# Layer 3's sums on a core's own half, with scans whose place in the buffer comes from a register, and work reordered across four queues of an eight-core kernel

## The chip, the cores and the metric

The kernel runs on the 8 cores of one Trainium2 chip (trn2). Each core computes one half of the tokens of one of four batch elements; no core sends anything to another. The metric is the device time in microseconds of the slowest core, as the median of several runs. The profile is one execution, shown for the slowest core.

## The reference, cut to what matters

The input is `x` (4 x 256 tokens x 256 channels) and a side input `fside` of the same shape. Four residual layers follow. Each takes its gate from a bidirectional recurrence over the 256 tokens, of which only the weights `w`, `u` differ from layer to layer:

```python
kf = fside; vf = fside
ek = exp(min(kf, 30)); ekv = ek * vf
nf, df = forward scans of ekv, ek     # a = a * decay + ekv_t
nb, db = backward scans of ekv, ek
euk = exp(min(u + kf, 30))
num = nf + nb - ekv + euk * vf
den = df + db - ek + euk
out = sigmoid(r) * num / max(den, 1e-8) * (0.8 + 0.2 * tf)

x = x + L0_attn(cond(x, fside, fside, ...))      # layer 0: softmax attention, 16 heads
x = x + L0_ffn(cond(x, fside, fside, ...))       # layer 1: top-2 of 8 experts
x = x + L1_attn(cond(x, fside, fside, ...))      # layer 2: RWKV, 32 heads
x = x + L1_ffn(cond(x, fside, fside, ...))       # layer 3: fp8 matmul
```

The numerator and denominator of a layer don't depend on `x`; only `r` does. So the recurrences can be computed long before their layer.

## The kernel before, in words

Everything is held with channels on the 128 partitions, in two halves (`NB` = 2), and 256 tokens along the free dimension. A pair of cores shares a batch element. Both cores compute layers 0 to 2 for all 256 tokens, as attention and the recurrences need them; in the RWKV output and in layer 3 each has only its own 128 tokens (`OWN`), which begin at 0 or 128. The program is the same on all cores, so the start is a number in memory (`offset`), which VectorE loads into a register (`own`, L1106) and uses in addresses.

The order of the work is written out by hand, one list for each engine, with semaphores between them. What matters here:

- **The scans** (`scan`, L871): `tensor_tensor_scan` on VectorE, 128x256 forward (L877) and 128x255 backward (L875), four of each for a layer (numerator m = 0 and denominator m = 1, two channel halves). They write `fwd` and `bwd`, of which layers of even and of odd number each have a half. Layer 1's scans end at 22 us, layer 2's run from 33 to 40 us, layer 3's are scattered: one ahead of `z1` (L1030), one and the backward pair of the denominator ahead of `z2` (L1111, L1112), the numerator's between the masked RWKV scores (L1175 to L1183).
- **The sums** (`layer_sum`, L320, `layer_recs`, L333): GpSimd adds forward and backward, adds the own key's term, and multiplies with the reciprocal that ScalarE makes from the denominator by a logarithm and an exponential. For layer 2 VectorE sums the denominator itself (L1006 to L1009), GpSimd the numerator. Each such GpSimd operation is 128x512, for layer 3 too, though only 128x256 of its result is used (L1204). `quotient` (L1012) on VectorE makes the Newton step from both products.
- **The own keys** (`add_u`, L885, on VectorE, `own_keys`, L416, on ScalarE, `own_values`, L316, on GpSimd): min(u + k, 30), its exponential, and that times the value.
- **Attention of layer 0**: TensorE computes scores (L538), VectorE takes row maxima (L969, L977), TensorE turns them (L595), VectorE adds them to the queries (`q_heads`, L984), TensorE computes the transposed scores, ScalarE takes exponentials (`probs`, L436), TensorE multiplies with the values (L612, L619), turns (L629), VectorE normalises (`znrm`, L1021 to L1023), TensorE turns back (L636), and the output projection (L683) follows, with ScalarE's sigmoid (L473).
- **Layer 1**: VectorE multiplies gate and quotient (`z1`, L1034); TensorE computes router logits (L700); then a chain of small VectorE instructions picks two experts and builds block-diagonal weights `bd` (L1046 to L1098). TensorE applies the first (L716), ScalarE the GELU in two instructions of 128x512 (L485), TensorE the second (L721), VectorE and ScalarE add the bias (L1108, L489), TensorE multiplies with `w3` (L727), ScalarE takes the sigmoid (L492).
- **Layer 2**: VectorE makes `z2` (L1121) and the four token-shifted mixes (`mix`, L1115; `mixr`, `mixk`, `mixv`, `mixg`), masks the scores (L1166), makes `state` (L1179), and the normalised output (L1195 to L1201). The weights of `v` are centred by head beforehand: `wvm` (mean, L1038, L1039) and `wvc` (L1040). `wbf` (L1101, L1103) is the fp8 weight of layer 3 turned into bf16.
- **SP's queue** issues the loads in their order of need; GpSimd's queue issues the two transfers that add the own tokens' weight to `wmask` (L352), behind its sums for layer 1.

The waits ahead of the two outputs of a step are few; a helper `link` makes an engine wait for the end of its own instruction just issued.

## Time and profile before

| | |
|---|---|
| median of 3 runs | 89.77 us (89.62 to 89.82) |
| the profiled execution | 89.82 us |
| its span, slowest core | 88.0 us (all cores: 87.3 to 88.0) |
| VectorE busy | 75.2 us, 85% of the span |
| TensorE busy | 71.9 us, 82% |
| ScalarE busy | 48.9 us, 56% |
| GpSimd busy | 32.5 us, 37% |
| mean granted TensorE clock of that core | 0.987 |
| share of the chain that ended last | VectorE 56%, TensorE 16%, ScalarE 13% |

The span runs from the first to the last instruction of a core; 1.82 us of the execution's time lie outside it. The chain that ended last is followed back from the last instruction, at each step to what released it. In the lists of single instructions, a duration begins when the engine takes the instruction up, some 0.09 us before its predecessor has left it, so durations of neighbours overlap a little. "idle before" names what ended the wait. Lines of GpSimd are called POOL, of VectorE DVE, of ScalarE ACT, of TensorE PE; DVEq is VectorE's sequencer.

### The profile page before, as it was taken

The page shows a single profiled execution, that of the slowest core. Times are in us where ns is not written, and L with a number is a line of the kernel's source. Part 1 is how long each engine was busy: PE and PEld are TensorE (multiplying, and loading weights), DVE is VectorE, ACT ScalarE, POOL GpSimd, SP SyncE. Part 2 cuts the span into 40 slices and gives each one's busy share as a digit, 9 for nine tenths or more (in the row PEclk, how much of TensorE's full clock was granted, in tenths as well). Part 3 has the DMA queues.
Part 4 walks back from the last instruction along what each step waited for, and adds up shares of the span by engine and source line. Part 5 has one row for each costly group of instructions (what it writes and reads, how often), then busy time and mean ns, then how long its engine had stood idle before and what let it go on. Part 6 is the DMA issues. An engine that isn't in the chain of part 4 may idle for free.

```text
span 88.0 us, 1620 instructions; the slowest of 8 cores (87.3 to 88.0 us)
## 1 busy us (share of the span) xinstructions
PE 71.9 (82%) x597; PEld 48.3 (55%) x598; DVE 75.2 (85%) x178; ACT 48.9 (56%) x111; POOL 32.5 (37%) x34
## 2 busy tenths in 40 slices
PE   5945986999996899998988997999999959977110
PEld 1312743685564445668653671774987849867010
DVE  0089999999999959999989799699999999975870
ACT  2344177599999959987890039752120391419200
POOL 7100000000999999305996000000079602991000
PEclk9999999999999999999999999999999999999995
DMA  0569999999940000499993000000000000000001
GB/s 9 174 102 212 252 244 371 290 336 292 364 143 0 0 0 0 60 179 216 216 223 67 7 0 0 0 0 0 0 0 0 0 0 7 0 0 0 4 7 60
DMA packets 2314, 8.44 MB, mean 96 GB/s; under 512 B 386, under 2 KB 1154, under 8 KB 1794
## 3 DMA queue, kind: packets, MB, share of 16 engines
q1 hardware_dynamic: 1730, 6.10, 23.5%
q0 software_dynamic: 288, 2.10, 12.1%
q10 hardware_dynamic: 288, 0.14, 0.6%
q8 instruction: 5, 0.08, 0.4%
q14 instruction: 3, 0.02, 0.1%
HBM read 8.20 MB, written 0.13 MB: 95 GB/s over the span
## 4 chain that ended last, share of the span: by engine, by line
DVE 56%; PE 16%; ACT 13%; issue 7%; DMA 4%; DVEq 1%
DVE fwd L877 7%; DVE bwd L875 6%; ACT probs L436 4%; DMA small<-in_small 4%; DVE row_max L969 4%; DVE eu L887 4%; PE bank L807 3%; ACT L381 3%; DVE z L1034 3%; DVE probs L1116 3%; DVE row_max L977 3%; DVE zaug L1116 2%; PE bank L612 2%; DVE rest L1143 1%; ACT wmask L387 1%
## 5 line engine op out<-in xcount | busy, mean ns | idle before, releaser
L318 POOL TENSOR_TENSOR eu<-eu,fk 128x512 f32<-128x512 f32 x3 | 3.8, 1268 | 36.2 <-DVE bwd L875 19.6
L877 DVE TENSOR_TENSOR_SCAN fwd<-numbers,seq 128x256 f32<-128x256 f32 x16 | 12.6, 808 | 0.0
L387 ACT ACTIVATE wmask<-consts,numbers 128x128 f32<-128x128 f32 x32 | 9.9, 392 | 0.8 <-DVE numbers L948 0.8
L875 DVE TENSOR_TENSOR_SCAN bwd<-seq,numbers 128x255 f32<-128x255 f32 x16 | 10.2, 665 | 0.0
L324 POOL TENSOR_TENSOR fwd<-fwd,bwd 128x512 f32<-128x512 f32 x5 | 6.4, 1277 | 9.2 <-DVE bwd L875 9.2
L381 ACT ACT_TABLE_LOAD x6 | 7.7, 1283 | 1.7 <-PEq L1301 1.6
L545 PE MATMUL bank<-still 128*128 128x512 bf16 x23 | 6.6, 448 | 1.1 <-POOL still L306 1.1
L532 PE MATMUL bank<-consts_bf 128*128 128x512 bf16 x24 | 6.7, 381 | 0.6 <-DVE q_heads L984 0.4
L326 POOL TENSOR_TENSOR eu<-eu,fwd 128x512 f32<-128x512 f32 x5 | 6.9, 1379 | 0.4
L436 ACT ACTIVATE probs<-bank 128x1024 f32<-128x1024 f32 x6 | 5.8, 1022 | 0.9 <-PE bank L538 0.9
L545 PEld LDWEIGHTS bank<-still 128*128 128x128 bf16 x24 | 2.6, 112 | 4.6 <-issue 1.7
L1166 DVE TENSOR_TENSOR probs<-bank,wmask 128x1024 f32<-128x1024 f32 x4 | 4.8, 1210 | 0.0
L969 DVE TENSOR_REDUCE row_max<-bank 128x4 f32<-128x1024 f32 x4 | 4.8, 1208 | 0.0
L770 PE MATMUL bank<-rest,q_heads 32*128 32x128 f32 x64 | 4.6, 283 | 0.0
L770 PEld LDWEIGHTS bank<-rest,q_heads 32*128 32x128 f32 x64 | 3.9, 186 | 1.0 <-issue 0.7
L532 PEld LDWEIGHTS bank<-consts_bf 128*128 128x128 bf16 x24 | 2.2, 97 | 3.9 <-DVE q_heads L984 1.5
L338 POOL TENSOR_TENSOR eu<-eu,rec 128x512 f32<-128x512 f32 x3 | 4.0, 1342 | 0.4
L579 PE MATMUL bank<-z,weights 128*128 128x256 f32 x16 | 3.9, 386 | 0.2 <-DVE z L942 0.2
L892 DVE TENSOR_SCALAR numbers<-small 128x8 f32<-128x8 f32 x1 | 0.2, 171 | 4.3 <-DMA small<-in_small 4.3
L887 DVE TENSOR_SCALAR eu<-fk,small 128x256 f32<-128x256 f32 x8 | 3.7, 503 | 0.0
L479 ACT ACTIVATE sgp<-below 128x8 f32<-128x8 f32 x1 | 0.2, 208 | 6.0 <-DVE below L1069 6.0
L538 PE MATMUL bank<-q_heads,k_heads 32*128 32x256 f32 (+1 forms) x64 | 3.5, 341 | 0.0
(215 smaller groups left out, 179.2 us busy)
## 6 DMA issues: line engine op xcount, KB each, us to landing
switch<-in_switch SPq DMA_DIRECT2D x1, 2048.0 KB, 15.3
wmask<-in_own POOLq DMA_DIRECT2D x2, 1024.0 KB, 11.5
weights<-in_weights SPq DMA_DIRECT2D x1, 1280.0 KB, 18.1
weights<-in_weights SPq DMA_DIRECT2D x1, 768.0 KB, 7.1
weights<-in_weights SPq DMA_DIRECT2D x1, 512.0 KB, 9.9
consts<-in_consts SPq DMA_DIRECT2D x1, 345.0 KB, 8.1
fk<-in_fside SPq DMA_DIRECT2D x1, 256.0 KB, 3.4
x<-in_x SPq DMA_DIRECT2D x1, 256.0 KB, 3.6
```

Source lines behind the costliest of these rows:

```text
L324: link(G.tensor_tensor(f[:, m], f[:, m], bwd[:, l % 2, m], ALU.add))
L326: ins = G.tensor_tensor(eu[:, l, m], eu[:, l, m], f[:, m], ALU.add)
L381: A.add_instruction(mybir.InstLoadActFuncSet(name=nc.get_next_instruction_name(), act_func_set_id=which))
L387: A.activation(wmask[:, h], const("negd"), ACT.Exp, scale=lam[:, h:h + 1]).then_inc(s["wmask"], 1)
L436: A.activation(probs[:, 2 * u + rp], pair(base + 2 * rp)[:].rearrange("p (b n) -> p b n", b=2), ACT.Exp, scale=D0 ** -0.5).then_inc(s["pro ...
L532: mm(four(base + g, n), identb, mask[kind].unsqueeze(1).to_broadcast([P, 512 // n, n]), start=True, stop=False)
L545: mm(bk(at), still[:, 0:P], still[:], start=True, stop=True)
L770: last = mm(pair((4, 0)[n % 2])[:, 512 * rr + e * P:512 * rr + (e + 1) * P], kown[rows, kb], rm[rows, kb, e], start=True, stop=True, tile_ ...
L875: return V.tensor_tensor_scan(bwd[:, l % 2, m, k, 0:T - 1][:, ::-1], seq[:, m, k, 1:T][:, ::-1], decay.to_broadcast([P, T - 1]), 0.0, ALU. ...
L877: return V.tensor_tensor_scan(fwd[:, l % 2, m, k], decay.to_broadcast([P, T]), seq[:, m, k], 0.0, ALU.mult, ALU.add)
L887: last = V.tensor_scalar(eu[:, l, 0, k], fk[:, k], col(U_COL[l] + k), 30.0, ALU.add, ALU.min)
L969: V.reduce_max(wide_max(kb, rp), pair(base + 2 * rp)[:].rearrange("p (g e t) -> p g e t", g=2, e=2), axis=X).then_inc(s["max_done"], 1)
```

## The change

Layer 3's forward and backward scans still run over all 256 tokens, but write into buffers of 384 columns, at a place that depends on the register, so that the core's own 128 tokens always lie at the same columns. Sums, reciprocal, products and the quotient of layer 3 are then done on these alone (128x256), at fixed addresses; their own keys come from a new input `fown` (128 KB, the core's half of `fside`). For that the register is loaded earlier (behind the own keys of layer 3, ahead of the second row maxima), and `offset` comes by ScalarE's queue. A small memset restores the zero column of the shifted backward buffer.

Other parts of the diff: layer 2's numerator is summed and multiplied by VectorE (three operations ahead of `z1`), so GpSimd keeps one product of layer 2. The denominator's two forward scans of layer 3 both stand behind `z1`; the mean `wvm` moves ahead of the second `q_heads`, and `wvc` behind the experts' bias. `gain` moves behind the first two scans. The gates go into the block-diagonal weights in one `scalar_tensor_tensor` each, and the bias sum gets them in two operations. The GELU is done in four instructions of 128x256, and TensorE's first expert product in four of 256 columns; the second writes to banks 0 and 1. The `wbf` pair moves into the loop of the normalised output.

```diff
-        fwd = sb("fwd", [P, 2, 2, NB, T])
-        bwd = sb("bwd", [P, 2, 2, NB, T])
+        fwd_even, bwd_even = (sb(n, [P, 2, NB, T]) for n in ("fwd_even", "bwd_even"))
+        fwd_odd, bwd_odd = (sb(n, [P, 2, NB, T + OWN]) for n in ("fwd_odd", "bwd_odd"))
+        fwds = fwd_even[:], fwd_odd[:, :, :, 0:T]
+        bwds = bwd_even[:], bwd_odd[:, :, :, 0:T]
+        fown = sb("fown", [P, NB, OWN])
...
+        own_sum, own_back = fwd_odd[:, :, :, OWN:T], bwd_odd[:, :, :, OWN - 1:T - 1][:, :, :, ::-1]
...
+            sp.dma_start(fown[:], d["fown"]).then_inc(s["in_fown"], 16)
             sp.dma_start(wall[:, 3:5], d["weights"][:, 3:5]).then_inc(s["in_o0"], 16)
...
             layer_sum(1, 0)
+            pool.wait_ge(s["num_sum1"], 1)
+            G.memset(bwd_odd[:, :, :, OWN - 1:OWN], 0.0).then_inc(s["own_padded"], 1)
             layer_recs(1)
             own_values(2)
...
-            layer_sum(2, 0)
-            layer_recs(2)
+            pool.wait_ge(s["eukv"], 3)
+            pool.wait_ge(s["rec"], 2)
+            G.tensor_tensor(eu[:, 2, 1], fwds[0][:, 1], rec[:, 2], ALU.mult).then_inc(s["rec_used"], 1)
...
             pool.wait_ge(s["rm"], 1)
-            own_values(3)
-            layer_sum(3, 1)
-            layer_sum(3, 0)
-            layer_recs(3)
+            pool.wait_ge(s["in_fown"], 16)
+            pool.wait_ge(s["euk"], 4)
+            G.tensor_tensor(own_eukv[:], own_euk[:], fown[:], ALU.mult).then_inc(s["eukv"], 1)
+            pool.wait_ge(s["eukv"], 4)
+            pool.wait_ge(s["scan_done"], SCANS_DONE[3, 1])
+            link(G.tensor_tensor(own_sum[:, 1], own_sum[:, 1], own_back[:, 1], ALU.add))
+            link(G.tensor_tensor(own_euk[:], own_euk[:], own_sum[:, 1], ALU.add))
+            G.tensor_scalar(own_euk[:], own_euk[:], 1e-8, None, ALU.max).then_inc(s["den_max3"], 1)
...
-            for k in range(TOPK):
-                act.wait_ge(s["h_full"], k + 1)
-                A.activation(gel[:, k], bk(4 + k), ACT.Gelu, bias=ew[:, k, DH:DH + 1]).then_inc(s["gel"], 1)
+            for kb in range(NB):
+                for k in range(TOPK):
+                    act.wait_ge(s["h_full"], 2 * kb + k + 1)
+                    A.activation(gel[:, k, kb * T:(kb + 1) * T], bk(4 + 2 * kb + k)[:, 0:T], ACT.Gelu,
+                                 bias=ew[:, k, DH:DH + 1]).then_inc(s["gel"], 1)
...
+                f = fwds[l % 2][:, m, k] if l < 3 else fwd_odd[:, m, k, bass.ds(OWN - own, T)]
+                b = bwds[l % 2][:, m, k, 0:T - 1][:, ::-1] if l < 3 else bwd_odd[:, m, k, bass.ds(own, T - 1)]
...
             take(1)
-            add_u(3)
+            dve.wait_ge(s["in_fown"], 16)
+            for k in range(NB):
+                last = V.tensor_scalar(own_eukv[:, k], fown[:, k], col(U_COL[3] + k), 30.0, ALU.add, ALU.min)
+            last.then_inc(s["u_added"], 1)
+            dve.wait_ge(s["in_offset"], 16)
+            own = dve.value_load(offset[0:1, 0:1], min_val=0, max_val=OWN)
             dve.wait_ge(s["s_full"], 2)
...
             max_into_q(0)
             take(1)
+            dve.wait_ge(s["in_rwkv"], 16)
+            link(V.reduce_sum(wvm[:], mat("v1").rearrange("p k (h c) -> p (k h) c", c=D1), axis=X))
+            wvm_ready = step(V.tensor_scalar(wvm[:], wvm[:], 1.0 / D1, None, ALU.mult))
             max_into_q(1)
...
+            quotient(1)
+            link(V.tensor_tensor(fwds[0][:, 0], fwds[0][:, 0], bwds[0][:, 0], ALU.add))
+            dve.wait_ge(s["eukv"], 3)
+            link(V.tensor_tensor(eu[:, 2, 0], eu[:, 2, 0], fwds[0][:, 0], ALU.add))
+            dve.wait_ge(s["rec"], 2)
+            num2 = step(V.tensor_tensor(eu[:, 2, 0], eu[:, 2, 0], rec[:, 2], ALU.mult))
             dve.wait_ge(s["num_sum1"], 1)
             dve.wait_ge(s["den_max1"], 1)
-            quotient(1)
-            scan(3, 1, False, 0)
             dve.wait_ge(s["ratio"], 1)
             for k in range(NB):
                 dve.wait_ge(s["sig"], 1 + k)
                 V.scalar_tensor_tensor(z1[:, k], sig[:, 1, k], gain, ratio[:, 1, k], ALU.mult,
                                        ALU.mult).then_inc(s["z1"], 1)
-            dve.wait_ge(s["in_rwkv"], 16)
-            link(V.reduce_sum(wvm[:], ...
-            link(V.tensor_scalar(wvm[:], wvm[:], 1.0 / D1, None, ALU.mult))
-            V.tensor_tensor(wvc[:] ...
-                            ALU.subtract).then_inc(s["wvc"], 1)
+            dve.wait_ge(s["own_padded"], 1)
+            scans(3, 1, False)
             dve.wait_ge(s["lg_full"], 1)
...
             for k in range(TOPK):
-                last = V.tensor_scalar(ew[:, k, DH + 1:EB], ew[:, k, DH + 1:EB], gate[:, k:k + 1], None, ALU.mult)
-            link(last)
-            for k in range(TOPK):
-                last = V.tensor_tensor(bd[:, 1, k].rearrange("p (h c) -> p h c", h=8),
-                                       outer(ew[:, k, DH + 1:2 * DH + 1], 8), inner(const("bdm"), DH), ALU.mult)
+                last = V.scalar_tensor_tensor(bd[:, 1, k].rearrange("p (h c) -> p h c", h=8),
+                                              outer(ew[:, k, DH + 1:2 * DH + 1], 8), gate[:, k:k + 1],
+                                              inner(const("bdm"), DH), ALU.mult, ALU.mult)
             last.then_inc(s["bd2"], 1)
...
+            after(wvm_ready)
+            V.tensor_tensor(wvc[:].rearrange("p k (h c) -> p (k h) c", c=D1), ...
             dve.wait_ge(s["b2s"], 1)
-            dve.wait_ge(s["w16"], 1)
-            link(V.tensor_scalar(w16[:].bitcast(U16), ...
-            V.tensor_scalar(wbf[:].rearrange("p k o -> p (k o)"), ...
-            dve.wait_ge(s["in_offset"], 16)
-            own = dve.value_load(offset[0:1, 0:1], min_val=0, max_val=OWN)
             dve.wait_ge(s["e_full"], 1)
-            V.tensor_scalar(zF[:, 0], bk(6)[:, 0:T], b2s[:], None, ALU.add).then_inc(s["experts0"], 1)
+            V.tensor_scalar(zF[:, 0], bk(0)[:, 0:T], b2s[:], None, ALU.add).then_inc(s["experts0"], 1)
+            after(num2)
             quotient(2)
             V.tensor_scalar(gam2, col(GAMMA_COL, NB), -0.5, None, ALU.mult)
-            scan(3, 1, False, 1)
             scans(3, 1, True).then_inc(s["scan_done"], 1)
...
+                if k == 0:
+                    dve.wait_ge(s["w16"], 1)
+                    link(V.tensor_scalar(w16[:].bitcast(U16), ...
+                    V.tensor_scalar(wbf[:].rearrange("p k o -> p (k o)"), ...
...
-            V.scalar_tensor_tensor(rat3[:], eu[:, 3, 1, :, bass.ds(own, OWN)], 2.0, eu[:, 3, 0, :, bass.ds(own, OWN)],
+            V.scalar_tensor_tensor(rat3[:], own_euk[:], 2.0, own_eukv[:], ALU.subtract,
```

## Rows read from the trace of the kernel before

**Rows 1.** The page's first line.

```profile
span 88.0 us, 1620 instructions; the slowest of 8 cores (87.3 to 88.0 us)
```

**Rows 2.** The chain that ended last: start us, us, what.

```profile
44.77 2.32 DVE z L1034 x2
...
48.56 0.42 DVE lmask L1046
...
59.12 0.86 DVE k_heads L1121 x2
...
65.19 1.84 DVE probs L1116 x2
...
72.00 0.49 PE bank L800 x2
```

**Rows 3.** The timeline from 40 to 48 us: start us, us, engine, line, form.

```profile
40.65 0.63 ACT L392 ACTIVATE rec<-rec 128x512 f32<-128x512 f32 x1
...
41.97 0.68 DVE L1014 SCALAR_TENSOR_TENSOR ratio<-eu 128x512 f32<-128x512 f32 x1
...
43.91 1.48 POOL L338 TENSOR_TENSOR eu<-eu,rec 128x512 f32<-128x512 f32 x1
...
47.15 1.07 PE L700 MATMUL bank<-switch,z 128*32 128x256 f32 x16 [0.35 <-DVE z L1034]
```

**Rows 4.** The timeline of VectorE and GpSimd at 24 to 26 us.

```profile
24.22 0.56 DVE L887 TENSOR_SCALAR eu<-fk,small 128x256 f32<-128x256 f32 x1
...
24.70 1.43 DVE L887 TENSOR_SCALAR eu<-fk,small 128x256 f32<-128x256 f32 x1
24.71 1.27 POOL L326 TENSOR_TENSOR eu<-eu,fwd 128x512 f32<-128x512 f32 x1
```

**Rows 5.** The timeline at 31 to 38 us, and two lines of 47 us.

```profile
31.49 1.27 POOL L340 TENSOR_TENSOR eu<-eu,rec 128x512 f32<-128x512 f32 x1
...
32.26 0.69 DVE L984 TENSOR_TENSOR q_heads<-q_heads,bank 128x512 f32<-128x512 f32 x1 [1.01 <-PE bank L595]
32.72 1.27 POOL L318 TENSOR_TENSOR eu<-eu,fk 128x512 f32<-128x512 f32 x1
32.87 1.68 DVE L877 TENSOR_TENSOR_SCAN fwd<-numbers,seq 128x256 f32<-128x256 f32 x1
...
33.32 1.15 PE L538 MATMUL bank<-q_heads,k_heads 32*128 32x256 f32 x16
...
34.69 3.86 ACT L436 ACTIVATE probs<-bank 128x1024 f32<-128x1024 f32 x4
...
47.02 0.67 DVE L1038 TENSOR_REDUCE wvm<-weights 128x64 f32<-128x512 f32 x1
47.72 0.20 DVE L1039 TENSOR_SCALAR wvm<-wvm 128x64 f32<-128x64 f32 x1
```

**Rows 6.** Register operations of L1106 (ns min/median/max, first and last start); the timeline's L1204.

```profile
L1106 DVEq TENSOR_LOAD <-offset x1: 547/547/547, 55.4 to 55.4; - x1
L1106 DVEq FUSED_REGOPS  x1: 219/219/219, 56.0 to 56.0; - x1
...
81.16 0.43 DVE L1204 SCALAR_TENSOR_TENSOR sig<-eu 128x256 f32 x1 [0.26 <-issue]
```

**Rows 7.** The timeline from 54 to 59 us.

```profile
54.02 0.37 DVE L1092 TENSOR_SCALAR ew<-ew,gate 128x17 f32<-128x17 f32 x2
...
54.98 1.99 PE L721 MATMUL bank<-probs,bd 128*128 128x256 f32 x8 [0.51 <-DVE bd L1095]
...
58.43 0.91 ACT L492 ACTIVATE sig<-bank,small 128x256 f32<-128x256 f32 x2 [0.89 <-PE bank L727]
```

**Rows 8.** Line L1116, the mixes into `probs`: ns min/median/max, first and last start.

```profile
L1116 DVE SCALAR_TENSOR_TENSOR probs<-probs,small,k_heads x4: 345/500/1351, 60.6 to 65.7; 128x128 f32<-128x128 f32 x4
```

**Rows 9.** The timeline, GpSimd at 65 us and VectorE at 80 us.

```profile
65.57 1.31 POOL L324 TENSOR_TENSOR fwd<-fwd,bwd 128x512 f32<-128x512 f32 x1
...
80.01 0.29 DVE L1197 TENSOR_TENSOR eu<-eu 128x128 f32<-128x128 f32 x1 [1.13 <-ACT eu L514]
```

More of the change, by code:

```diff
@@ L202, in build @@
         rat3 = reuse(sig, 1 * M, "p (k t) -> p k t", n=M, k=NB)
+        own_sum, own_back = fwd_odd[:, :, :, OWN:T], bwd_odd[:, :, :, OWN - 1:T - 1][:, :, :, ::-1]
+        own_eukv, own_euk = (reuse(eu, (3 * 2 + n) * N, "p (k t) -> p k t", n=M, k=NB) for n in range(2))
+        own_rec = reuse(rec, 3 * N, "p (k t) -> p k t", n=M, k=NB)
         x3 = reuse(z0, 0, "p (k t) -> p k t", n=M, k=NB)
@@ L308, in _ @@
             for n in range(2):
-                last = G.memset(bwd[:, n, :, :, T - 1:T], 0.0)
+                last = G.memset(bwds[n][:, :, :, T - 1:T], 0.0)
             last.then_inc(s["bwd_padded"], 1)
@@ L453, in _ @@
             decay_mask(13, 22)
-            own_keys(3)
+            act.wait_ge(s["u_added"], 4)
+            A.activation(own_euk[:], own_eukv[:], ACT.Exp).then_inc(s["euk"], 1)
             act.wait_ge(s["den_max1"], 1)
-            reciprocal(1, eu[:, 1, 1])
+            reciprocal(rec[:, 1], eu[:, 1, 1])
             decay_mask(22, 28)
@@ L465, in _ @@
             act.wait_ge(s["den_max2"], 1)
-            reciprocal(2, fwd[:, 0, 1])
+            reciprocal(rec[:, 2], fwds[0][:, 1])
             for kb in range(NB):
@@ L506, in _ @@
             act.wait_ge(s["den_max3"], 1)
-            reciprocal(3, eu[:, 3, 1])
+            reciprocal(own_rec[:], own_euk[:])
             for kb in range(NB):
@@ L557, in _ @@
                 pe.wait_ge(s["bwd_den0"], k + 1)
-                last = mm(bk(2 * k)[:, 0:T], ident, bwd[:, 0, 1, k], start=False, stop=(k == 1))
+                last = mm(bk(2 * k)[:, 0:T], ident, bwds[0][:, 1, k], start=False, stop=(k == 1))
                 if k == 0:
@@ L714, in _ @@
             pe.wait_ge(s["bd1"], 1)
-            for k in range(TOPK):
-                mm(bk(4 + k), bd[:, 0, k], flat(z1[:]), start=True, stop=True).then_inc(s["h_full"], 1)
+            for kb in range(NB):
+                for k in range(TOPK):
+                    mm(bk(4 + 2 * kb + k)[:, 0:T], bd[:, 0, k], z1[:, kb], start=True, stop=True).then_inc(s["h_full"], 1)
             pe.wait_ge(s["bd2"], 1)
@@ L904, in _ @@
             link(V.tensor_scalar(dec, dw, dfac, None, ALU.mult))
-            V.tensor_scalar(gain, csum, -0.2, -0.8, ALU.mult, ALU.add)
             dve.wait_ge(s["ek"], 1)
@@ L910, in _ @@
             scan(0, 1, True, 0).then_inc(s["bwd_den0"], 1)
+            V.tensor_scalar(gain, csum, -0.2, -0.8, ALU.mult, ALU.add)
             add_u(0)
@@ L1005, in _ @@
             after(step(scans(2, 1, True)))
-            link(V.tensor_tensor(fwd[:, 0, 1], fwd[:, 0, 1], bwd[:, 0, 1], ALU.add))
+            link(V.tensor_tensor(fwds[0][:, 1], fwds[0][:, 1], bwds[0][:, 1], ALU.add))
             dve.wait_ge(s["euk"], 3)
-            link(V.tensor_tensor(fwd[:, 0, 1], eu[:, 2, 1], fwd[:, 0, 1], ALU.add))
-            V.tensor_scalar(fwd[:, 0, 1], fwd[:, 0, 1], 1e-8, None, ALU.max).then_inc(s["den_max2"], 1)
+            link(V.tensor_tensor(fwds[0][:, 1], eu[:, 2, 1], fwds[0][:, 1], ALU.add))
+            V.tensor_scalar(fwds[0][:, 1], fwds[0][:, 1], 1e-8, None, ALU.max).then_inc(s["den_max2"], 1)
             scans(2, 0, False)
-            scans(2, 0, True).then_inc(s["scan_done"], 1)
+            after(step(scans(2, 0, True)))
             def quotient(l):
@@ new lines, in _ @@
+            last.then_inc(s["bd2"], 1)
+            link(V.tensor_scalar(b2s[:], ew[:, 0, EB - 1:EB], gate[:, 0:1], None, ALU.mult))
+            V.scalar_tensor_tensor(b2s[:], ew[:, 1, EB - 1:EB], gate[:, 1:2], b2s[:], ALU.mult,
+                                   ALU.add).then_inc(s["b2s"], 1)
+            after(wvm_ready)
+            V.tensor_tensor(wvc[:].rearrange("p k (h c) -> p (k h) c", c=D1),
+                            mat("v1").rearrange("p k (h c) -> p (k h) c", c=D1), inner(wvm[:], D1),
+                            ALU.subtract).then_inc(s["wvc"], 1)
@@ L1289, in core_arrays @@
     return {"small": np.concatenate([vecs, np.tile(row[None, :], (P, 1)), heads, parity, less], axis=1).astype(np.float32),
+            "fown": by_partition(h["fside_BxSxS_0"][b].T[:, half * OWN:half * OWN + OWN]),
             "offset": np.array([[half * OWN]], np.int32),
```

64 lines of the change are left out of this document (33 added, 31 removed).

## The prediction

> **What bounds the kernel now.** I read the page's head first: a span of 88.0 us on the slowest of eight cores [rows 1]. The profiled execution took 89.82 us, so 1.82 us lie around the span, and it stands 0.05 us above the median of 89.77 us. All sums are against 89.82. Then the chain of waits in order of time: from 6 to 68 us it is nearly always VectorE, with an attention stretch (31 to 44 us) that goes through TensorE and ScalarE; from 72.00 us on it is TensorE and ScalarE [rows 2]. So I ask of each edit whether it shortens VectorE's queue ahead of 72 us. Last the timeline, one instruction at a time, wherever a VectorE instruction took longer than its like: the two `z1` products took 2.32 us, while two of the same kind took 0.86 us at 59.12 [rows 2]. That difference is the main thing to see. At 44.77 us GpSimd was inside `eu<-eu,rec` [rows 3].
>
> **The port.** At 24.70 us a 128x256 `tensor_scalar` took 1.43 us, ending 0.15 us behind a GpSimd `tensor_tensor` of 24.71 + 1.27 = 25.98 us [rows 4]; a scan at 32.87 took 1.68 us, ending at 34.55, 0.56 us behind GpSimd's 32.72 + 1.27 = 33.99 us [rows 5]. Instructions that take one of two operands from PSUM (`q_heads`, 0.69 us at 32.26) ran through the same GpSimd work unhurt [rows 5]. So a VectorE instruction with all operands in SBUF waits for the GpSimd `tensor_tensor` that is under way, then slips in ahead of GpSimd's next one. The prediction is a count of such collisions.
>
> **The change, part by part.**
>
> **24 us.** `add_u(3)`, two 128x256 instructions, becomes two of 128x128. The first waited for an earlier GpSimd sum (0.56 us instead of about 0.35) and will still wait; the second was held to 25.98 [rows 4]. It is now ready some 0.07 us sooner, near 24.64, against GpSimd's 24.71. I take it that GpSimd still wins, as in the row, so VectorE is free at 26.05, a gain of 0.07; the other end is a gain of 0.6 (a rival below). Behind it comes the register load, moved here: TENSOR_LOAD 0.547, FUSED_REGOPS 0.219, an assertion 0.035 [rows 6]. If it starts when the sequencer reaches it (24.65), it is over by 25.5 and hidden below the held instruction; if it waits for the engine to be empty it costs about 0.65. I take zero, as the row's load started at 55.4 [rows 6], and the instruction ahead of it lasted to 55.64; both ends go to the range. `fown` and `offset` have to be there: 128 KB more on SP's queue, and one tiny issue more ahead of ScalarE's first table load. I take both as hidden: what waits for the weights behind `fown` runs at 31 us at the earliest. If that cover were gone, VectorE would stand still at 24 us for as long as the 128 KB are late.
>
> **31 us.** The mean of the weight groups (0.67 recorded, 0.61 from start to start, then 0.20 [rows 5]) moves into VectorE's 1.01 us wait ahead of the second `q_heads` [rows 5]. The reduction fits; the small `tensor_scalar` after it is ready at 31.82, and GpSimd is in 31.49 + 1.27 = 32.76, or 32.85 with the small memset that the change puts ahead. So it ends at 32.9, and `q_heads` starts at 32.93, 0.67 us late. The column scores then end at 33.32 + 1.15 + 0.67 = 35.14 instead of 34.47; ScalarE took them up at 34.8 [rows 5], so the attention chain is 0.35 late. VectorE's own queue: the first scan again waits for the GpSimd product, itself pushed back 0.15 to 0.2. Both ways the normalisation is 0.25 to 0.35 late. This is a loss: **-0.3**.
>
> **42 to 48.6 us.** GpSimd loses three of its layer-2 operations and keeps one product. It starts when ScalarE's reciprocal is done, 40.65 + 0.63 = 41.28 [rows 3], plus 0.35, and lasts 1.27: until 42.9. VectorE has, behind `znrm` (42.25), the quotient, which is held until 42.9 and takes 0.6 net (0.68 recorded [rows 3]); then the three layer-2 numerator operations at 0.62 each with their links; that is 45.35. The sigmoid, for which `z1` waited until 44.77, is there at 45.05. No GpSimd work is left that could hold `z1`: 0.86 us, so it ends at 46.2, against 44.77 + 2.32 = 47.09: **+0.9**, with the 0.3 above already in it. Next VectorE had 1.47 us of weight centring until 48.56 [rows 2]. Now two scans stand there, 2 x 0.59 = 1.2, and the 16 router matmuls after `z1` took 1.07 [rows 3], so both come to 47.4: **+0.25**.
>
> **48.6 to 60 us.** The two gate scalings (0.37 [rows 7]) and their link go, and the two block-diagonal products get a pointer scalar, for which I allow 0.04 us each: `bd2` is 0.3 us earlier. From 54.98 us on TensorE was busy for 2 x 1.99 us up to the sigmoid at 58.43 [rows 7]: it is the bound, so the sigmoid moves by those 0.3 us. The four halves of the GELU feed it in time, and the table load behind them ends at the same distance. The two `wbf` operations and the load leave VectorE's queue, but centring (0.6) and a second bias operation enter; both lie beside matmuls. One scan less stands ahead of `z2`, which started at 59.12 though its first sigmoid was over by 58.9: 0.2 more. **+0.5.**
>
> **60 to 72 us.** The two `mixg` took 1.84 us [rows 2] against some 0.55 for two of their kind alone (345 ns the shortest, 1351 the longest [rows 8]), held by GpSimd's sums, one of them at 65.57 for 1.31 us [rows 9]. These are half as long now: 0.67 by estimate. The first is over before `mixg` is ready (65.19), the second holds it to 65.76, the third holds the second `mixg` to about 66.55: **+0.3**, with 0 and +1.3 as ends. Half-length operations may line up either way.
>
> **Register-addressed scans.** There are eight; their length stays 256, only their place moves. One instruction addressed by a register had 0.26 us of idle time ahead of it [rows 6]; the register-addressed `mixr` from 60.6 us on took the shortest time of their line [rows 8]. On the path are the two before the router mask and the two before `state`. Ends: 0 and 4 x 0.26 = 1.05; I take **-0.1**, near the rows that had none.
>
> **The end.** From `state` on, TensorE goes on without VectorE [rows 2]. The halved sums and reciprocal of layer 3 were not waited for. The `wbf` pair (0.59 with its link) goes into a wait of 1.13 us for ScalarE [rows 9], and GpSimd is through by then. Zero.
>
> Sum: 0.9 + 0.25 + 0.5 + 0.3 - 0.1 = 1.85, so 89.82 - 1.85 = **88.0 us**.
>
> **The rivals.** (a) *The second small `tensor_scalar` gets the port at 24.7 us.* Then the load bounds at 25.5 and the maxima start 0.6 us earlier. The weight mean's second half meets an earlier GpSimd product and costs only 0.2; but the scans after it are held twice (to 32.9 and 34.7), and end at 35.3 instead of 35.13. The reciprocal comes early enough for the product to be over before the quotient; `z1` is bound by the sigmoid and ends at 45.8. That gives 0.4 more: 87.6 us. For it: VectorE's instruction is in its queue before GpSimd's. Against: at 24.70 against 24.71 it lost [rows 4]. In the Trainium skill, "SBUF — State Buffer", section "Who interferes with whom", issue order decides who blocks, which by the recorded starts would give VectorE the port; the time would be the 87.6 us of this case. The row at 24.70 speaks against taking it that literally.
>
> (b) *The register load waits for an empty engine.* The maxima are 0.6 late, the attention chain with them; the numerator work takes up most of that, `z1` ends at 46.4: 88.2 us. For it: the last instruction before the load ended only 0.27 us before the load did. Against: the load's recorded start.
>
> (c) *The gain of 42 us is given back at the port*: one more GpSimd `tensor_tensor` (1.27 [rows 4]) in the way of the small `tensor_scalar`, the scans or the quotient. Then `z1` ends where it did, and 0.25 + 0.5 + 0.3 - 0.1 is left: 88.9 us. For it: three all-SBUF operations that were GpSimd's are now VectorE's. Against: GpSimd has one operation left in that stretch.
>
> (d) *Slower: addressing by register is not prepared while the engine runs.* Price: 0.22 (the longest register operation) + 0.26 (the idle time) = 0.48 per scan [rows 6]. Two before the router mask, two before `state`, and two before `z2` less the 0.5 of slack there: 2.4 us, so 90.4. It decides from 0.46 us per scan on. Against: `mixr` [rows 8].
>
> (e) *Halving does nothing*: the GpSimd operations still hold `mixg` as long, and the ones at the end are waited for by nobody: 88.3.
>
> **Chances.** Forecast 0.40, (a) 0.20, (b) 0.12, (e) 0.08, (c) 0.13, (d) 0.04, and 0.03 for no change. With 87.0 for (a) together with a lucky `mixg`, the range is 87.1 to 89.1. It takes in (c), and leaves out (d). A measurement of this kernel can tell about 0.2% (0.18 us) from no change. Faster 0.93, within 0.2% 0.03, slower 0.04.
>
> **What would show it.** Right: two `z1` products in about 0.9 us, ended near 46.2; nothing of GpSimd's but memsets between 43 and 63 us; the weight mean's `tensor_scalar` recorded at about 1.1 us near 31.8; router mask near 47.4; `mixg` below 1.7 us in sum; idle time before `q_heads` gone. Wrong: the maxima starting at 25.5 (a) or 26.7 (b); idle time marked as issue ahead of scans (d); `z1` still near 47 (c).

## The result, and the profile after

| | before | after |
|---|---|---|
| median of the device time | 89.69 us (4 runs, 89.61 to 89.82) | 88.43 us (4 runs, 87.99 to 88.74) |
| ratio, with its 95% interval | | 0.9853 [0.9811, 0.9894] |
| the profiled execution, and its span on the slowest core | 89.82 us, 88.0 us | 88.17 us, 86.1 us |
| span as the mean over the eight cores, all runs | 87.5 us | 85.8 us |
| VectorE, TensorE, GpSimd busy | 75.2, 71.9, 32.5 us | 73.0, 72.2, 23.5 us |

The kernel is faster, by 1.3 us in the medians of this comparison and by 1.7 in two later ones. The spans differ by 1.75 us. The rest of the difference lies outside the spans, and the last section comes back to it. Medians are of all executions, while ratios and mean spans leave out the few disturbed ones, such as one of 95.06 us with four cores at a clock of 0.85 to 0.86, without which the median of "scans at a fixed place" below is 88.16 us.

The cleanest ruler needs no subtraction of averages. It runs from the landing of the first load (`small`) to the matmuls that use `state`. Behind them the chain goes through TensorE and ScalarE, and at its end through 3.3 us of VectorE's own instructions, which the change leaves alone (81.87 to 85.18 us before, 80.35 to 83.67 after). Before, the landing is at 4.30 us and `state` at 72.00 [rows 2], so 67.70. After, the chain of the slowest core (start us, us, what):

```profile
0.72 3.80 DMA small<-in_small
...
26.00 2.36 DVE row_max L1006 x2
...
45.86 0.47 DVE z L1075
46.37 1.93 PE bank L726 x32
48.31 1.06 PE bank L718 x4
...
54.53 1.99 PE bank L748 x8
56.52 1.78 PE bank L754 x8
58.36 2.32 PE bank L571 x10
60.70 2.05 PE bank L766 x16
62.75 1.85 PE bank L773 x8
64.60 1.09 PE bank L797 x16
...
70.47 0.49 PE bank L827 x2
```

The load lands at 4.52, `state` is there at 70.47: 65.95 us, which is 1.75 less. All eight cores show 65.9 to 66.0, against 67.7 on all eight before. From the router on the chain has changed its engine. Between 46 and 72 us it held 19.9 us of VectorE and 0.4 of TensorE before, and now, up to `state`, most of it is TensorE: ahead of the router's logits and from 54.53 us on. Only the choice of the experts between them (49.7 to 54.5 us, left out above) is still a chain of small VectorE instructions. Times below are of core 0; as its load landed 0.22 us later than the one before, "relative" means that 0.22 is taken off.

**24 us.** The timeline (columns as in [rows 4]):

```profile
24.42 0.69 DVE L1023 TENSOR_SCALAR eu<-fown,small 128x128 f32<-128x128 f32 x2
...
24.76 1.17 PE L564 MATMUL bank<-k_heads,q_heads 32*128 32x128 f32 x32
...
24.91 1.33 POOL L334 TENSOR_TENSOR eu<-eu,fwd_odd 128x512 f32<-128x512 f32 x1
...
26.00 1.23 DVE L1006 TENSOR_REDUCE row_max<-bank 128x8 f32<-128x1024 f32 x1 [0.89 <-PE bank L564]
```

Line by line (ns min/median/max, first and last start):

```profile
L1023 DVE TENSOR_SCALAR eu<-fown,small x2: 274/383/492, 24.4 to 24.8; 128x128 f32<-128x128 f32 x2
...
L1026 DVEq TENSOR_LOAD <-offset x1: 556/556/556, 22.1 to 22.1; - x1
```

The first of the two small `tensor_scalar`s was still held (0.49 us), and both are over by 25.11. The second took 0.27 us, so it began at 24.84, just ahead of GpSimd's sum at 24.91, and was not held. That is the event of rival (a). Its gain did not come: the maxima start at 26.00, and the row says what they waited for, 0.89 us for TensorE's scores. VectorE's wait at the port was standing in front of another wait almost as long. The maxima are 0.3 us earlier (relative), where rival (a) had 0.6. The register load began at 22.1 us, 2.5 us sooner than forecast and while VectorE was still at the maxima ahead of it, and is seen in no wait.

**31 us.**

```profile
31.80 1.27 POOL L347 TENSOR_TENSOR eu<-eu,rec 128x512 f32<-128x512 f32 x1
31.84 1.28 DVE L1038 TENSOR_SCALAR wvm<-wvm 128x64 f32<-128x64 f32 x1
...
33.04 0.68 DVE L1013 TENSOR_TENSOR q_heads<-q_heads,bank 128x512 f32<-128x512 f32 x1
```

An operation of 0.20 us [rows 5] takes 1.28, because GpSimd was ahead of it by 0.04 us. So `q_heads` starts when GpSimd's product ends. It was at 32.26 [rows 5] and is 0.56 late (relative); the normalisation (41.27 instead of 40.58) is 0.47 late. Forecast were 0.67 and "0.25 to 0.35".

**42 to 48 us.**

```profile
42.05 1.26 POOL L368 TENSOR_TENSOR eu<-fwd_even,rec 128x512 f32<-128x512 f32 x1 [5.91 <-ACT rec L414]
...
42.65 1.22 DVE L1051 SCALAR_TENSOR_TENSOR ratio<-eu 128x512 f32<-128x512 f32 x1
...
45.23 0.69 DVE L1069 TENSOR_TENSOR eu<-eu,rec 128x512 f32<-128x512 f32 x1
...
45.84 0.87 DVE L1075 SCALAR_TENSOR_TENSOR z<-sig,numbers,ratio 128x256 f32<-128x256 f32 x2
...
46.37 1.93 PE L726 MATMUL bank<-switch,z 128*32 128x256 f32 x32 [0.30 <-DVE z L1075]
46.63 1.26 DVE L906 TENSOR_TENSOR_SCAN fwd_odd<-numbers,seq 128x256 f32 x2
...
48.38 0.42 DVE L1082 TENSOR_TENSOR lmask<-bank,consts 128x256 f32<-128x256 f32 x1 [0.48 <-PE bank L726]
```

The two `z1` products take 0.87 us instead of 2.32, as forecast, and end at 46.71 instead of 47.09: 0.60 earlier (relative). The mask starts at 48.38 instead of 48.56, only 0.40 earlier (relative), and it waits 0.48 us for TensorE. L726 tells why: there are **32** router matmuls behind the first `z1`, in one block of 1.93 us, and the mask needs the last of them. In the kernel before, 16 of them ran while the second `z1` was held, and only the other 16 [rows 3] came behind it:

```profile
45.73 1.07 PE L700 MATMUL bank<-switch,z 128*32 128x256 f32 x16 [0.27 <-DVE z L1034]
```

**Experts, mixes.** The second expert product starts at 54.53 (54.98 before, [rows 7]), the sigmoid at 57.91 (58.43). The stage ends with the first token shift, which was at 60.15 and is at 59.57, so 0.80 earlier (relative): 0.40 of the mask and 0.40 of this stage. Before, and after:

```profile
60.15 0.42 DVE L1124 TENSOR_TENSOR probs<-k_heads 128x256 f32 x1 [0.17 <-DVE k_heads L1121]
```

```profile
59.57 0.42 DVE L1157 TENSOR_TENSOR probs<-k_heads 128x256 f32 x1 [0.17 <-DVE k_heads L1154]
```

Then the mixes:

```profile
63.76 0.72 POOL L376 TENSOR_TENSOR eu<-eu,fown 128x256 f32<-128x256 f32 x1 [19.51 <-DVE rest L1176]
...
64.53 0.98 DVE L1149 SCALAR_TENSOR_TENSOR probs<-probs,small,k_heads 128x128 f32<-128x128 f32 x2
64.53 0.97 PEld L797 LDWEIGHTS bank<-rest,q_heads 32*128 32x128 f32 x16 [0.33 <-issue]
64.53 1.16 PE L797 MATMUL bank<-rest,q_heads 32*128 32x128 f32 x16
64.56 0.80 POOL L379 TENSOR_TENSOR fwd_odd<-fwd_odd,bwd_odd 128x256 f32<-128x256 f32 x1
...
65.44 0.72 POOL L380 TENSOR_TENSOR eu<-eu,fwd_odd 128x256 f32<-128x256 f32 x1
```

The two `mixg` take 0.98 us instead of 1.84 [rows 2]. The first went in the gap between GpSimd's first and second operation, 0.03 us ahead of the second; the other waited a little (0.72 us by itself, 0.35 is its price without company). From the token shift to `state` the gain is 0.95, all of it at the two `mixg`: they lie 4.96 us behind the token shift in both kernels, and `state` 4.96 us behind their end. The busy time by stretch, from about 60 us to `state` (us; busy time and count of PE, PEld, DVE, ACT, POOL; clock), before and after:

```profile
60.00:72.00 12.00, 11.04 (x95) 8.72 (x93) 11.71 (x28) 3.50 (x8) 5.30 (x4) 1.00 0.00 0
```

```profile
60.00:70.47 10.47, 10.45 (x92) 8.39 (x89) 10.34 (x27) 2.53 (x5) 3.09 (x4) 1.00 0.01 2
```

TensorE is busy for 10.45 of 10.47 us, 0.68 of it with the matmuls on zeros (`keep_warm`) that stand ahead of the first mix product. By the profile the stage now runs at TensorE's pace; no run here made VectorE faster in it to test that. The three parts, 0.40 + 0.40 + 0.95, are the 1.75 us.

### The profile page after: what moved, and what is told of

Its sections match the earlier page's. It is cut to its first block, busy times and chain, and to the rows that moved or that the text cites. A ratio compares the mean times of both kernels' runs of the same rounds, so it can differ in the third digit from the quotient of the medians.

```text
span 85.8 us, 1642 instructions; the slowest of 8 cores (85.5 to 86.1 us)
## 1 busy us (share of the span) xinstructions
PE 72.0 (84%) x602; PEld 49.1 (57%) x602; DVE 73.0 (85%) x180; ACT 48.8 (57%) x113; POOL 23.5 (27%) x32
## 4 chain that ended last, share of the span: by engine, by line
PE 50%; DVE 32%; ACT 7%; DMA 4%; issue 3%; DVEq 1%
PE bank L564 5%; PE bank L797 5%; DMA small<-in_small 4%; PE bank L605 4%; PE bank L558 4%; PE bank L766 4%; PE bank L834 3%; PE bank L773 3%; DVE fwd_even L906 3%; ACT L403 3%; PE bank L571 3%; DVE bwd_even L904 3%; DVE row_max L1006 3%; DVE row_max L998 3%; PE bank L748 2%
## 5 line engine op out<-in xcount | busy, mean ns | idle before, releaser
L571 PE MATMUL bank<-still 128*128 128x512 bf16 x24 | 7.1, 460 | 1.1 <-POOL still L314 1.1
L326 POOL TENSOR_TENSOR eu<-eu,fk 128x512 f32<-128x512 f32 x2 | 2.5, 1272 | 19.6 <-DVE bwd_odd L904 19.6
L376 POOL TENSOR_TENSOR eu<-eu,fown 128x256 f32<-128x256 f32 x1 | 0.7, 729 | 19.5 <-DVE rest L1176 19.5
L906 DVE TENSOR_TENSOR_SCAN fwd_even<-numbers,seq 128x256 f32<-128x256 f32 x8 | 5.8, 745 | 0.0
L904 DVE TENSOR_TENSOR_SCAN bwd_even<-seq,numbers 128x255 f32<-128x255 f32 x8 | 5.2, 665 | 0.0
L906 DVE TENSOR_TENSOR_SCAN fwd_odd<-numbers,seq 128x256 f32<-128x256 f32 (+1 forms) x8 | 5.2, 675 | 0.0
L904 DVE TENSOR_TENSOR_SCAN bwd_odd<-seq,numbers 128x255 f32<-128x255 f32 (+1 forms) x8 | 5.1, 668 | 0.0
L605 PEld LDWEIGHTS bank<-z,weights 128*128 128x128 f32 x16 | 2.9, 189 | 1.1 <-DVE z L971 0.6
L564 PE MATMUL bank<-k_heads,q_heads 32*128 32x256 f32 (+1 forms) x64 | 3.5, 341 | 0.0
```

The costliest lines, as they stand in the source:

```text
L564: last = mm(four(base + g, n)[:, b], left(rows, e, c), right(rows, e, c), start=False, stop=(b == len(blocks) - 1), tile_position=(32 * g, 0))
L571: mm(bk(at), still[:, 0:P], still[:], start=True, stop=True)
L605: last = mm(bk(at)[:, 0:T], mat(name + "0")[:, k, o * P:(o + 1) * P], z0[:, k], start=(k == 0), stop=(k == NB - 1))
L904: return V.tensor_tensor_scan(b, seq[:, m, k, 1:T][:, ::-1], decay.to_broadcast([P, T - 1]), 0.0, ALU.add, ALU.mult)
L906: return V.tensor_tensor_scan(f, decay.to_broadcast([P, T]), seq[:, m, k], 0.0, ALU.mult, ALU.add)
```

## The experiments

My theory after reading the two traces was that the sum had come out through two terms that were off in opposite directions: the mask's 1.15 us was really 0.4, and `mixg`'s 0.3 nearly 1. Each part was undone by itself to tell. The kernels of one group ran on one chip, beside the kernel before (89.69 to 89.81 us in its medians). For each I give the ratio to before with its interval, the span as mean over the cores, and the ruler from `small` to `state` on core 0; three executions of the changed kernel gave 65.95 to 65.96 on the ruler, so it resolves 0.05 us where the changed kernel's own medians of device time lie 0.4 us apart. Device times of different groups were taken on different chips.

| kernel | device us | ratio to before | mean span | ruler | ruler against changed |
|---|---|---|---|---|---|
| changed, second comparison | 88.03 | 0.9811 [0.9794, 0.9829] | 85.8 | 65.96 | |
| numerator on GpSimd | 88.95 | 0.9923 [0.9892, 0.9954] | 86.1 | 66.36 | +0.41 |
| layer 3 at full length | 89.07 | 0.9941 [0.991, 0.9971] | 86.8 | 66.77 | +0.82 |
| scans at a fixed place | 88.48 | 0.9853 [0.981, 0.9896] | 85.85 | 65.95 | 0 |
| experts undone | 88.44 | 0.9858 [0.9804, 0.9912] | 86.0 | 66.24 | +0.29 |
| GELU halves undone | 88.10 | 0.9811 [0.9789, 0.9833] | 85.85 | 66.06 | +0.11 |
| weight mean folded | 88.24 | 0.9806 [0.975, 0.9861] | 85.1 | 65.32 | -0.63 |
| `z1` sooner | 88.12 | 0.983 [0.9775, 0.9884] | 85.4 | 65.65 | -0.30 |
| both of these | 87.92 | 0.9778 [0.9725, 0.983] | 84.8 | 65.06 | -0.89 |
| changed, third comparison | 88.11 | 0.9839 [0.9798, 0.9881] | 85.8 | 65.95 | |
| both of these, again | 87.97 | 0.98 [0.9775, 0.9825] | 84.8 | 65.03 | -0.92 |

**The changed kernel again**, as the measure of the first group.

> The changed kernel itself, for the ratio that the others are compared with. The profiled execution of it stood 0.985 to the kernel before; all theories expect 0.98 to 0.987. Its span was 2.2 us shorter, so 0.976 would be expected if the time outside the span were the same in both.

88.03 us and a mean span of 85.8, so the spans repeat within 0.1 us and the median of the device time moved by 0.4 between two comparisons. The expectation misread the span: it was shorter by 1.9 us on the slowest core (88.0 and 86.1) and by 1.75 in the mean, not by 2.2. Its 0.985 is the ratio of the medians; that of the profiled executions is 0.982.

**Layer 2's numerator back on GpSimd.** VectorE's three operations go, the quotient of layer 2 waits no longer for them.

```diff
-            pool.wait_ge(s["eukv"], 3)
+            layer_sum(2, 0)
             pool.wait_ge(s["rec"], 2)
+            pool.wait_ge(s["num_sum2"], 1)
+            G.tensor_tensor(eu[:, 2, 0], eu[:, 2, 0], rec[:, 2], ALU.mult)
             G.tensor_tensor(eu[:, 2, 1], fwds[0][:, 1], rec[:, 2], ALU.mult).then_inc(s["rec_used"], 1)
```

> Changed kernel, but layer 2's numerator is summed and multiplied by GpSimd again. Theory T (the 32 router matmuls take 1.93 us in a row once both z1 are there, and bound the router mask): z1's second half comes 0.4 us later, held by GpSimd again, but its first half is 0.1 to 0.2 us earlier, so the mask starts within 0.2 us of the changed kernel's and the time stays within 0.3 us of it. Prediction's step: taking the numerator off GpSimd was worth 0.9 us at z1 and all of it went on to the mask; undone, 0.9 to 1.1 us slower than the changed kernel.

The ruler says 0.41, the mean span 0.3: between the two, and nearer to mine. The device time alone, 88.95 against 88.03 us on the same chip, would have said 0.92 and borne out the prediction's step; but here 1.9 to 3.1 us lie outside the spans, and 1.8 to 1.9 in the changed kernel's executions beside it. The timeline:

```profile
44.80 1.26 POOL L370 TENSOR_TENSOR eu<-fwd_even,rec 128x512 f32<-128x512 f32 x1
45.03 1.71 DVE L1072 SCALAR_TENSOR_TENSOR z<-sig,numbers,ratio 128x256 f32<-128x256 f32 x2 [1.33 <-ACT sig L499]
...
46.40 1.93 PE L728 MATMUL bank<-switch,z 128*32 128x256 f32 x32 [0.70 <-DVE z L1072]
```

The collision is back, 1.71 us for the two `z1` instead of 0.87. But VectorE is also ready for `z1` sooner: it stands still for 1.33 us until the sigmoid is there, where the changed kernel has three operations. From the landing of `small` (4.13 here) the router matmuls start at 42.27, in the changed kernel at 46.37 - 4.52 = 41.85, which is the 0.4 of the ruler. So the move takes away a hold of 0.84 us, and puts `z1` behind some 0.4 us of VectorE's own queue. The router matmuls are one block of 1.93 us in both.

**Layer 3 at full length.** Scans to fixed places, own keys, sums, reciprocal and products on 128x512, own half picked at the end, as before; the rest of the change stays.

```diff
-                f = fwds[l % 2][:, m, k] if l < 3 else fwd_odd[:, m, k, bass.ds(OWN - own, T)]
+                f = fwds[l % 2][:, m, k]
...
-            link(G.tensor_tensor(own_sum[:, 1], own_sum[:, 1], own_back[:, 1], ALU.add))
-            link(G.tensor_tensor(own_euk[:], own_euk[:], own_sum[:, 1], ALU.add))
...
+            own_values(3)
+            layer_sum(3, 1)
+            layer_sum(3, 0)
+            layer_recs(3)
```

> Changed kernel, but layer 3 as before: scans at a fixed place, own keys, sums, reciprocal and products over all 256 tokens; all the rest of the change stays. Theory T (halving was worth the whole of mixg's stall, since the four GpSimd operations passed in step with VectorE): the two mixg take 1.8 us instead of 0.98 and the end is 0.8 to 1.1 us later than in the changed kernel. Prediction's step: halving is worth 0.3 us. Rival e: nothing.

```profile
31.77 0.93 DVE L1020 TENSOR_SCALAR wvm<-wvm 128x64 f32<-128x64 f32 x1
...
63.34 1.27 POOL L326 TENSOR_TENSOR eu<-eu,fk 128x512 f32<-128x512 f32 x1 [19.51 <-DVE rest L1158]
...
64.11 1.92 DVE L1131 SCALAR_TENSOR_TENSOR probs<-probs,small,k_heads 128x128 f32<-128x128 f32 x2
...
64.56 1.31 POOL L332 TENSOR_TENSOR fwd_odd<-fwd_odd,bwd_odd 128x512 f32<-128x512 f32 x1
```

0.82 us on the ruler (66.76 to 66.80 on all eight cores), 1.0 in the mean span, as my theory had it; the prediction's 0.3 is refuted. The traced execution took 90.17 us, of which 2.9 lie outside its spans; these are like those of the others. The two `mixg` alone cost 0.94 (1.92 against 0.98). The 0.12 between that and the ruler comes from 31 us: there the small `tensor_scalar` is held for 0.93 instead of 1.28, and `q_heads` starts 28.40 us behind the landing of `small` (4.22 here) instead of 28.52. GpSimd's products begin 0.12 sooner in this kernel, whose queue lacks the change's small memset of 0.10 us just ahead of them; that it is the memset was not tested by itself. The 0.24 gained at the maxima is gone in this kernel, and `q_heads` is none the later for it. At full length GpSimd's first operation lasts until 64.61 and is in the way of a `mixg` that comes at 64.11, and the second holds the other one. At half length the first is over at 64.48, before `mixg` comes at 64.53.

**Scans at a fixed place.** This kernel sums the wrong half of layer 3 on half of the cores; its work is otherwise the same.

```diff
-                f = ... if l < 3 else fwd_odd[:, m, k, bass.ds(OWN - own, T)]
+                f = ... if l < 3 else fwd_odd[:, m, k, OWN:OWN + T]
```

> Changed kernel, but layer 3's eight scans write at a place fixed in the program, so that layer 3's sums are those of the wrong half on half of the cores; the register is still loaded at the same place. Theory T and the forecast: 0 to 0.1 us faster, nothing that can be measured. Rival d (addressing by register is not prepared while the engine runs): 1 us or more faster.

The ruler is the same to 0.01 us. Registers in the scans' addresses cost nothing here; in the changed kernel's trace their preparation shows as operations of 0.05 to 0.1 us in VectorE's sequencer, with no idle time of the engine behind them. Rival (d) falls.

**The experts' part undone**: gates scaled beforehand, GELU and first product in two.

```diff
-                last = V.scalar_tensor_tensor(bd[:, 1, k]..., outer(ew[:, k, DH + 1:2 * DH + 1], 8), gate[:, k:k + 1], ...
+                last = V.tensor_scalar(ew[:, k, DH + 1:EB], ew[:, k, DH + 1:EB], gate[:, k:k + 1], None, ALU.mult)
+            link(last)
+            for k in range(TOPK):
+                last = V.tensor_tensor(bd[:, 1, k]..., outer(ew[:, k, DH + 1:2 * DH + 1], 8), ...
```

> Changed kernel, but the expert block as before: gates multiplied into the weights by two extra instructions ahead of the block-diagonal products, GELU and first expert product in two instructions each. The prediction's step and theory T agree: bd2 0.3 us later, and since TensorE is busy without a gap from there to the sigmoid, z2 and the end 0.3 to 0.4 us later than in the changed kernel. Rival: the halves of the GELU are what lets TensorE start early, then 0.6 us or more.

And **the GELU halves undone alone**, the gates left in place:

```diff
-            for kb in range(NB):
-                for k in range(TOPK):
-                    act.wait_ge(s["h_full"], 2 * kb + k + 1)
-                    A.activation(gel[:, k, kb * T:(kb + 1) * T], bk(4 + 2 * kb + k)[:, 0:T], ACT.Gelu, ...
+            for k in range(TOPK):
+                act.wait_ge(s["h_full"], k + 1)
+                A.activation(gel[:, k], bk(4 + k), ACT.Gelu, bias=ew[:, k, DH:DH + 1]).then_inc(s["gel"], 1)
```

> The changed kernel with the GELU in two instructions of 128x512 and the first expert product in two, as in the kernel before; the gates stay in the block-diagonal weights. My theory: the stage was sped up by bd2 alone, TensorE is bound there by the product with w3 and by work put ahead of it, so nothing changes, within 0.1 us in the distance from the first load to state. Rival: the halves let the second expert product start sooner and the whole 0.28 that both edits are worth is theirs: state 0.2 to 0.3 later.

0.29 for both, 0.11 for the halves alone: just beyond the 0.1 that I had allowed, and far from the rival's 0.28. With the halves undone TensorE's second product takes 2.11 us instead of 1.99, as it waits for the second GELU:

```profile
54.06 2.11 PE L745 MATMUL bank<-probs,bd 128*128 128x256 f32 x8 [0.23 <-DVE bd L1125]
54.61 1.16 PEld L745 LDWEIGHTS bank<-probs,bd 128*128 128x128 f32 x6 [0.25 <-ACT probs L509]
```

So about 0.2 us are `bd2`'s and 0.1 the halves'. The remaining 0.1 of that stage's 0.40 was not isolated; one scan less ahead of `z2` is what is left of the change there, and from the sigmoid's start to `z2` it was 0.69 us (58.43 to 59.12) and is 0.60 (57.91 to 58.51).

**The weight mean folded.** The 0.2 us `tensor_scalar` that was held for 1.28 is taken out, and its factor goes into the later centring.

```diff
-            wvm_ready = step(V.tensor_scalar(wvm[:], wvm[:], 1.0 / D1, None, ALU.mult))
...
-            V.tensor_tensor(wvc[:]..., mat("v1")..., inner(wvm[:], D1), ALU.subtract)
+            V.scalar_tensor_tensor(wvc[:]..., inner(wvm[:], D1), -1.0 / D1, mat("v1")..., ALU.mult, ALU.add)
```

> Changed kernel, but the small tensor_scalar of the weight mean (held at the port for 1.28 us ahead of the second q_heads) is gone: the sum stays, and the centring multiplies it by -1/8 and adds in one scalar_tensor_tensor. Theory T (the held instruction delays the column scores, and ScalarE's second exponentials, by 0.3 us; VectorE's scans after it gain nothing, as they meet one more GpSimd operation instead, but wait 0.4 us for TensorE at znrm anyway): q_heads 0.6 us earlier, znrm and everything after it 0.3 us earlier, 0.3 us faster than the changed kernel. Rival (the scans bound znrm): within 0.1 us of the changed kernel.

```profile
31.91 0.69 DVE L1013 TENSOR_TENSOR q_heads<-q_heads,bank 128x512 f32<-128x512 f32 x1 [0.42 <-PE bank L621]
32.52 2.42 DVE L906 TENSOR_TENSOR_SCAN fwd_even<-numbers,seq 128x256 f32<-128x256 f32 x2
32.74 1.65 POOL L326 TENSOR_TENSOR eu<-eu,fk 128x512 f32<-128x512 f32 x1
```

`q_heads` waits for TensorE again, and the ruler falls by 0.63, twice what I expected. Counted from the landing of `small`, `q_heads` starts at 27.71 here, 27.96 in the kernel before and 28.52 in the changed one; ScalarE's exponentials at 30.15, 30.39 and 30.79. So the hold costs 0.64 at ScalarE, of which only 0.40 shows against the kernel before: the 0.25 gained at 24 us was eaten by it. All that hangs on those exponentials moves along, layer 2's reciprocal and the GpSimd product that holds the quotient among it. The device time doesn't show this gain: 88.24 us here, against 88.03 and 88.11 of the changed kernel on other chips, with 2.0 to 3.2 us outside the spans. The rows also show that the port works both ways: two scans took 2.42 us (1.26 undisturbed) and the GpSimd product between them 1.65 (1.27 alone).

**`z1` sooner.** Layer 2's last product moves from ahead of `z1` to behind the router's sums.

```diff
-            num2 = step(V.tensor_tensor(eu[:, 2, 0], eu[:, 2, 0], rec[:, 2], ALU.mult))
             dve.wait_ge(s["num_sum1"], 1)
...
             V.reduce_sum(lgr[:], lmask[:], axis=X).then_inc(s["lgr"], 1)
+            num2 = step(V.tensor_tensor(eu[:, 2, 0], eu[:, 2, 0], rec[:, 2], ALU.mult))
```

> Changed kernel, but the last of layer 2's three numerator operations stands behind the router's row sum, where VectorE waits for TensorE, instead of ahead of z1. Theory T (the router mask is bound by 1.93 us of matmuls counted from the first z1): first z1 0.4 to 0.5 us earlier, mask as much earlier, and 0.15 us given back at the logits: 0.3 us faster than the changed kernel. Prediction's step (VectorE's two scans bound the mask as much as the matmuls do): mask 0.5 us earlier as well, so the two differ only in whether VectorE still waits for the matmuls at the mask: T says 0.4 us of idle time stays there.

```profile
44.96 0.88 DVE L1073 SCALAR_TENSOR_TENSOR z<-sig,numbers,ratio 128x256 f32<-128x256 f32 x2 [0.30 <-ACT sig L497]
...
45.50 1.93 PE L726 MATMUL bank<-switch,z 128*32 128x256 f32 x32
...
47.50 0.42 DVE L1080 TENSOR_TENSOR lmask<-bank,consts 128x256 f32<-128x256 f32 x1 [0.48 <-PE bank L726]
```

-0.30, as expected in sum, though both its terms were smaller: from the landing of `small` the first `z1` and the mask are 0.34 earlier (0.4 to 0.5 expected), and 0.04 is given back at the logits (0.15 expected). From the start of the first `z1` to the mask it is 47.50 - 44.96 = 2.54 us, and in the changed kernel 48.38 - 45.84 = 2.54 too. That distance alone doesn't tell matmuls from scans, as both follow `z1`. What tells is the wait: VectorE still stands 0.48 us for L726 at the mask, in both kernels.

**Both together**, and again beside the changed kernel on one chip.

> Both of the edits before: the gains add up if the two stretches are bound one after the other, 0.6 us faster than the changed kernel (ratio to the kernel before 0.974 to 0.976); 0.3 us if they are not.

> The changed kernel once more, on the chip of the two kernels sent beside it. Spans of about 85.8 us as the mean over the cores, about 88.1 us of device time.

> Weight mean folded and layer 2's last product behind the router mask, once more, beside the changed kernel on one chip. If the mean held at the port and the first z1 are what keeps the changed kernel from more, the mean span over the cores is 0.9 to 1.0 us below that of the changed kernel, and device time lower by the same if the time outside the span is alike in both. If the earlier 1 us was a matter of that chip, the difference is below 0.3.

-0.89 and -0.92 on the ruler: the two add up, and the mean span is 1.0 us below the changed kernel's, twice. Device time shows little of it: 87.97 against 88.11 us on the same chip. This version is ahead of both kernels in its spans; in device time it is ahead of the kernel before, and not clearly ahead of the changed one.

## Why the prediction came out

The forecast of 88.0 us (range 87.1 to 89.1) holds the measured 88.43 and, in later comparisons, 88.03 and 88.11. The forecast gain was 1.85 us, all of it inside the span, and the span is 1.75 shorter. But the sum is better than its terms.

- **24 us, forecast 0.07 and then rounded to nothing**: about 0.3. The times were right: the second `tensor_scalar` was ready 0.07 us ahead of GpSimd's sum (24.84 and 24.91, forecast 24.64 and 24.71 with the load 0.22 sooner). "I take it that GpSimd still wins" failed: VectorE had the port first, and GpSimd's sum took 1.33 us instead of 1.27. What rival (a) expected of that event, 87.6 us, did not follow, since TensorE's scores were next in line; the step missing in both was to ask when the scores of the second unit are there. The trace on the port: VectorE issued first at 24.84 against 24.91 and at 64.53 against 64.56 and was not held, second at 31.84 against 31.80 and was; at 24.70 against 24.71 [rows 4] it is recorded first and was held all the same. The Trainium skill, "SBUF — State Buffer", section "Who interferes with whom", says that issue order decides who blocks. The trace agrees in these, where the starts lie 0.03 us or more apart; at 0.01 us the recorded start doesn't tell the order.
- **31 us, forecast -0.3**: against the kernel before, ScalarE's exponentials are 0.40 late (forecast 0.35) and the normalisation 0.47. The hold itself costs more, 0.63, but the gain of 24 us lies inside; the two terms together were forecast at -0.3 and came to about -0.4.
- **42 us, `z1`, forecast +0.9**: 0.60. GpSimd's product that holds the quotient ended at 43.31, 0.19 later (relative) than the forecast 42.9, as ScalarE's reciprocal came later; and the three operations behind the quotient took 2.13 us (43.79 to 45.92) where 3 x 0.62 was forecast. The hold of the quotient itself (1.22 instead of 0.68) was foreseen.
- **The mask, forecast 0.25 more, 1.15 in all, near 47.4**: 0.40, at 48.38. This step failed by 0.75 us. "The 16 router matmuls after `z1` took 1.07, so both come to 47.4" counted from the second `z1` only. In the kernel before, the first `z1` came out long before the second and half of the 32 matmuls ran in between; with both together all 32 stand behind them, 1.93 us. A line of the timeline with "x16" is half of a group whose other half is an earlier line.
- **Experts, forecast +0.5**: 0.40; 0.29 of it by undoing.
- **`mixg`, forecast +0.3, ends 0 and 1.3**: 0.95 from the token shift to `state`, 0.82 by undoing. The step that failed is the line-up: two holds were counted from estimated GpSimd times of 0.67, and with 0.72 and a first operation that begins 0.77 us ahead of `mixg`, only one short hold is left. The line-up hung on 0.03 us: with a first operation of 0.67, GpSimd's second would by these rows have begun at some 64.51, ahead of `mixg` at 64.53 (an estimate).
- **Register-addressed scans, forecast -0.1**: 0.
- **The end, 0**: "from 72.00 us on it is TensorE and ScalarE" overlooked the 3.3 us of VectorE at the very end, but they are alike in both kernels. From `state` to ScalarE's last sigmoid it is 9.56 us before and 9.57 after. The `wbf` pair (76.39 us) is hidden as forecast.
- **Rivals**: (b), the load waiting for an empty engine, fell with the maxima at 26.00; (c) did not occur, since `z1` is free; (d) fell by its experiment; (e) fell, as halving is the largest single part.

The mask was 0.75 too high and `mixg` 0.65 too low. The total held because the two offset each other, which is luck and not insight. What held as forecast is that `z1` is free (0.87 us for both), that `q_heads` is late, that the experts give 0.4 (forecast 0.5), and that register addresses cost next to nothing.

## What to carry to other kernels

When a held instruction is freed, look for what is next to arrive at the same consumer, and count all the work behind the first half of the producer, not the part that the old trace shows behind its end. The same instruction that costs 0.2 us alone costs 1.3 when it is issued 0.04 us behind a GpSimd operation of two SBUF operands; folding such a small one into a later instruction was worth 0.63 us, more than moving three sums to another engine (0.41). Where the time of a run scatters, measure parts between two events inside the trace.
